# First layer of a mixture: the last 64-row products of two neighbouring chunks in the two halves of the array

**Trace summary.** The page is one execution under the profiler, slowest core; times in us unless marked ns, Lnnn a source line. Parts: engine busy times, 40 slices in busy tenths (PEclk is TensorE's granted clock), DMA queues, the critical chain, the costliest instruction groups (busy, mean ns, idle before and its releaser), DMA issues.

```text
span 642.9 us, 10004 instructions
## 1 busy us (share of the span) xinstructions
PE 587.1 (91%) x3580; PEld 520.5 (81%) x3580; DVE 394.3 (61%) x815; ACT 354.0 (55%) x630; POOL 173.5 (27%) x256
## 2 busy tenths in 40 slices
PE   5798887799689888899999999999999999999997
PEld 4767566567567777879999999997768899999996
DVE  0383674545756667454967766745664886677655
ACT  0172553223366777655766776645462677667751
POOL 3000000100146775521000000000113868869000
PEclk9998897687979998699999999999999999999999
DMA  9982000360224900000834432110010733233001
GB/s 280 352 254 93 1 0 1 118 228 0 65 54 104 233 0 1 1 23 15 198 101 108 108 104 85 55 46 1 2 23 1 200 115 104 71 79 80 1 1 33
DMA packets 38549, 53.65 MB, mean 83 GB/s; under 512 B 4458, under 2 KB 30072, under 8 KB 38364
## 3 DMA queue, kind: packets, MB, share of 16 engines
q1 hardware_dynamic: 36188, 51.44, 28.3%
q10 hardware_dynamic: 2032, 1.63, 1.1%
q0 software_dynamic: 288, 0.04, 0.0%
HBM read 50.47 MB, written 3.67 MB: 84 GB/s over the span
## 4 chain that ended last, share of the span: by engine, by line
PE 68%; DVE 15%; ACT 5%; DMA 3%; issue 3%; POOL 3%; SPq 1%; ACTq 1%; DVEq 0%; POOLq 0%
PE P L801 21%; PE P L760 20%; PE P L1856 2%; DMA patches<-in_patches 2%; PE P L2048 2%; PE P L1925 2%; PE P L434 2%; DMA raw<-in_w 1%; PE P L2056 1%; PE P L1968 1%; POOL rstd L338 1%; DVE stats L313 1%; PE P L2199 1%; PE P L2008 1%; POOL pt_lo L1035 1%
## 5 line engine op out<-in xcount | busy, mean ns | idle before, releaser
L566 ACT ACTIVATE gelus<-P,b1now 128x334 f32<-128x334 f32 x192 | 102.1, 540 | 88.7 <-PE P L760 86.9
L801 PE MATMUL P<-hid_hi,w_parts 128*128 128x334 f32 x576 | 122.1, 321 | 0.6 <-DVE hid_lo L705 0.6
L699 DVE TENSOR_TENSOR gelus<-gelus,cwB 128x668 f32<-128x668 f32 x84 | 71.1, 854 | 63.4 <-ACT gelus L566 63.3
L338 POOL TENSOR_TENSOR rstd<-varr,neghalf 128x3 f32<-128x3 f32 (+1 forms) x22 | 18.2, 828 | 320.1 <-DVE varr L319 320.0
L801 PEld LDWEIGHTS P<-hid_hi,w_parts 128*128 128x128 f32 x576 | 96.3, 192 | 3.1 <-issue 1.6
L801 PE MATMUL P<-hid_lo,w_parts 128*128 128x334 f32 x384 | 91.2, 319 | 0.0
L705 DVE TENSOR_TENSOR hid_lo<-gelus,hid_hi 128x668 fp32r<-128x668 f32 x93 | 74.5, 850 | 2.3 <-ACT hid_hi L573 2.2
L573 ACT ACTIVATE hid_hi<-gelus 128x668 fp32r<-128x668 f32 x96 | 67.6, 754 | 11.0 <-DVE gelus L699 11.0
L1035 POOL TENSOR_TENSOR pt_lo<-pt,pt_hi 128x668 fp32r<-128x668 f32 (+1 forms) x36 | 59.2, 1644 | 37.5 <-ACT pt_hi L1201 37.3
L801 PEld LDWEIGHTS P<-hid_lo,w_parts 128*128 128x128 f32 x384 | 66.5, 192 | 0.0
L760 PE MATMUL P<-x_hi,w1a_hi 128*128 128x334 f32 x192 | 62.0, 323 | 1.6 <-ACT gelus L566 1.6
(11 more groups left out here) (313 smaller groups left out, 1076.6 us busy)
## 6 DMA issues: line engine op xcount, KB each, us to landing
raw<-in_w SPq DMA_DIRECT2D x16, 576.0 KB, 5.9
raw<-in_w SPq DMA_DIRECT2D x16, 384.0 KB, 3.7
raw<-in_w SPq DMA_DIRECT2D x32, 192.0 KB, 4.8
cwB<-cw_rows SPq DMA_DIRECT2D x28, 167.0 KB, 3.1
k_group<-k_start SPq DMA_DIRECT2D x3, 1002.0 KB, 7.1
patches<-in_patches SPq DMA_DIRECT2D x2, 1280.0 KB, 12.1
vst<-v_start SPq DMA_DIRECT2D x1, 2304.0 KB, 10.2
wqkv<-in_qkv_w SPq DMA_DIRECT2D x1, 1536.0 KB, 14.2
```

Source lines behind the costliest of these rows:

```text
L338: nc.gpsimd.tensor_tensor(rstd[:, t], varr[:, t], neghalf[:, t], ALU.pow).then_inc(s("ln_rstd"), 1)
L566: nc.scalar.activation(gelus[b][:, c, :], P[:, (6 * b + c) % 4, 0:NP], ACT.Gelu if moe == 0 else ACT.Gelu_apprx_tanh, bias=b1now[par][:, c ...
L699: nc.vector.tensor_tensor(both, both, weight.unsqueeze(1).broadcast_to([128, 2, NP]), ALU.mult).then_inc(s("moe_scaled"), 1)
L801: last = nc.tensor.matmul(dst, w, x_, start=False, stop=(done and n >= 3 and c == HC - 1))
```

**Starting point.**

| what | value |
|---|---|
| runs | 645.75 us median (640.49, 645.75, 646.01) |
| profiled execution | 644.87 us, span 642.9 us |
| TensorE busy | 587.1 us, 91% of the span |
| TensorE weight loads busy | 520.5 us, 81% |
| VectorE busy | 394.3 us, 61% |
| ScalarE busy | 354.0 us, 55% |
| chain of waits | TensorE 68%, VectorE 15%, ScalarE 5%, DMA 3% |
| first layer (L760) on the chain | 20% |
| second layer (L801) on the chain | 21% |

**Task.**

```python
for e in range(E):                       # layer 0, E = 8
    he = jax.nn.gelu(t @ w1[e].T + b1[e], approximate=False)
    ye = he @ w2[e].T + b2[e]
    out = out + cw[:, e:e + 1] * ye
# layer 1: the same with approximate gelu
h = jax.nn.gelu(jnp.einsum('bnd,edf->bnef', x, w1) + b1)
y = jnp.einsum('bnef,efd->bned', h, w2) + b2
ffn_out = jnp.einsum('bne,bned->bnd', comb, y)
```

**Change tried.** The calls of `hidden` say which chunks they do, and `PAIRED` says which of these form pairs (all six; 0 and 1; 2 to 5; 4 and 5; of chunks 1 to 5 the last four). A chunk in a pair does its first four products as before. After the fourth product of the second chunk, the last product of each follows: `w1b` by `x_lo` for the first chunk on rows 0 to 63, and a new tile `w1c` by `x_lo` for the second on rows 64 to 127. Rows 64 to 127 of `w1b` by `x_lo`, the low by low term that the full product included, are left out for these chunks. `w1c` holds the weights of the odd chunks in its rows 64 to 127; ScalarE writes it with a copy of 64 x 384 elements per expert, ahead of that of `w1b`. It shares its place with `b2s`, which is lengthened from 40 to 128 partitions. The other terms, the waits on the gelus and the number of products stay.

```diff
+PAIRED = {(0, 1, 2, 3, 4, 5): (0, 1, 2, 3, 4, 5), (0, 1): (0, 1), (2, 3): (2, 3), (4, 5): (4, 5), (2, 3, 4, 5): (2, 3, 4, 5),
+          (0,): (), (1,): (), (2,): (), (3,): (), (1, 2, 3, 4, 5): (2, 3, 4, 5)}
...
-        b2s = sb("b2s", [32 + EXPERTS, 2, B2_COLS])
+        b2s = sb("b2s", [128, 2, B2_COLS])
+        w1c = nc.alloc_sbuf_tensor_at("w1c", [128, 2, HID // 2], F32R, offset=nc.lookup_mloc(b2s).addr)
...
             for n in which:
+                if n == 1:
+                    nc.scalar.activation(w1c[64:128, par, :].rearrange("p (c f) -> p c f", f=128),
+                                         raw1[par][64:128, 1, :].rearrange("p (c two f) -> p c two f", two=2, f=128)[:, :, 1, :], ACT.Copy)
                 nc.scalar.activation(*pairs[n], ACT.Copy).then_inc(s("w_hi"), 1)
...
+                alone = c not in PAIRED[chunks]
                 terms = ((w1a_hi, x_hi, 0), (w1a_hi, x_lo, 0), (w1a_lo, x_hi, 0), (w1b, x_hi, 1), (w1b, x_lo, 1))
-                for n, (w, x_, k) in enumerate(terms):
+                for n, (w, x_, k) in enumerate(terms if alone else terms[:4]):
                     last = nc.tensor.matmul(P[:, (6 * b + c) % 4, 0:NP], w[par][:, f], x_[:, k, cols], start=(n == 0), stop=(n == 4))
-                last.then_inc(s("moe_h1"), 1)
+                if alone:
+                    last.then_inc(s("moe_h1"), 1)
+                elif c % 2 == 1:
+
+                    up = slice(64, 128)
+                    nc.tensor.matmul(P[:, (6 * b + c - 1) % 4, 0:NP], w1b[par][0:64, (c - 1) * 128:c * 128], x_lo[0:64, 1, cols],
+                                     start=False, stop=True).then_inc(s("moe_h1"), 1)
+                    nc.tensor.matmul(P[:, (6 * b + c) % 4, 0:NP], w1c[up, par, c // 2 * 128:(c // 2 + 1) * 128], x_lo[up, 1, cols],
+                                     start=False, stop=True).then_inc(s("moe_h1"), 1)
```

More of the change, by code:

```diff
@@ L745, in turned_y, with hidden @@
                     (slice(0, TXT), slice(first + 2, first + 3), P[0:TXT, Y_BANKS[b][1], 0:C].unsqueeze(1)))
-        def hidden(pe, moe, e, par, b, chunks=range(HC)):
+        def hidden(pe, moe, e, par, b, chunks=tuple(range(HC))):
             cols = slice(b * NP, (b + 1) * NP)
```

**Forecast.** TensorE was taken as the limit in both mixtures. 645.75 - 12.4 us of saved slots + 1.0 us of copies = 634.4, stated as 635 us for some start offset, with a range of 630.5 to 641.5.

**Effect.** New time over old: 1.035, so slower.

The kernel after the change takes 667.4 us in the median (665.2 to 669.2) against 645.8 us: the ratio is 1.035, with a 95% interval of 1.029 to 1.042. The prediction was 635 us.

A forecast was written before the change was run, and what follows sets the result against it.

The forecast's parts named there:

- share one slot of TensorE: Last two products of a pair: if they stream together, nine slots in place of ten, saving 0.153 us per pair.
- 81 of the 92 pairs: Pairs taken to lie on the chain, the rest in each mixture's first expert: 81 x 0.153 = 12.4 us off.
- 1 us of copies: Added ScalarE copy per expert: idle time in the steady part, about 0.5 us twice on the chain at first experts.
- start offset between the two halves: Between a pair's two 64-row products: some offset, for which the sum of 634.4 us was stated as 635.
- the prediction's rival: In pairs: halves do not overlap, size changes drain 0.05 us twice each, 9 us, plus copies: about 655 us; chance 0.05.
- a bank held for four more products: A pair's first bank, held for four more products: costs nothing, as four banks rotate.
- 80 products of 32 rows in 2.3 us: Small tiles elsewhere in the kernel: one starts every 29 ns, each lasts 322 ns, taken as showing that tiles stream together.

**Why the prediction was wrong.**

The idea was that the last products of two neighbouring chunks (a pair), 64 rows each, would share one slot of TensorE (the 0.153 us from one product of 334 columns to the next), that 81 of the 92 pairs lie on the chain of waits, and that 81 slots, 12.4 us, would fall away for 1 us of copies: 635 us. Measured were 667.4 us, against 645.8 us before.

**The main cause.** Each change between products on the full 128-row array and products on a 64-row tile costs about 0.20 us of TensorE's time, and each pair makes two of them. The load of the weights behind such a change starts together with its own product (the load path is idle for 0.20 us going in and 0.17 us coming out), where loads otherwise start a whole product ahead. What inside the engine holds it back no run shows. A pair saves one slot of 0.153 us and pays 2 x 0.20 us, so it loses 0.24 us. The 21 stretches of three pairs between the second layers of the two steady parts take 63 x 0.244 = 15.4 us of the 20.2 us between the two profiled spans. The other 4.8 us lie in the other stretches, with 29 more pairs, the copies, and other granted clocks; they are not split further. With full-array products in the very same order the steady pace was the old one, 9.19 us from second layer to second layer against 9.18 before and 9.89 with the pairs.

**The step that failed.** The sum counted slots only and put the changes between full and half array at nothing, without a reason; its one allowance was 0.6 us for a start offset between the two halves, and there was none. The change stood only in the prediction's rival, which gave a slower kernel a chance of 0.05, and there it was taken as 0.05 us, a figure that rests on no row. It measured 0.20 us, four times that. With it the prediction's 81 pairs on the chain give 81 x (0.40 - 0.153) = 20.0 us more, plus 1 us of copies: 667 us, an estimate that comes close to the 667.4 us measured; all 92 pairs would give 669.5 us. The other half of that rival, that the halves would not overlap, did not come true.

**Side by side was right.** The two halves started at the same 373.65 us, although they write the same output partitions of two banks. When the pair was done twice in a row, the second pair added only 0.16 us for two products. With both halves in the same rows, where they cannot share a slot, a pair cost 0.39 us more than before, and side by side 0.24: some 0.14 us of the expected 0.153 per pair were really saved. The Trainium skill, page "TensorE: Matmul & The Clock Gate", section "Part 3: Packing small matmuls — row/col tiling", has a start distance of about 4 ns between products on different tiles; the trace agrees as far as its steps of 10 ns go: both at 373.65.

**Number of changes, not of small products.** With each half behind the four other products of its own chunk, so four changes and none side by side, the kernel took 725.2 us and a pair cost 0.78 us more than before: 0.196 per change. With both halves one behind the other in the lower rows it took 673.8 us, and a pair cost 0.39 us more: two changes, nothing saved. The second load there was not late. It started at 373.89 us, beside a product that had started at 373.78 in the same rows; so loads do run ahead between products of one tile size, and are held back where the size changes. The Trainium skill, page "TensorE: Matmul & The Clock Gate", section "Step-by-step: what each phase is for", has two ways for a load to run ahead: into row groups that do not conflict, or into a background weight buffer. The second fits the loads in the same rows; that no load runs ahead across a change between 128-row and 64-row products is what these runs show.

**Not the number of rows.** With the last product on 96 rows, by itself in each chunk, the products kept their distance of 0.15 us, and the kernel took 654.4 us in one run.

**The copy and the order.** The prediction had the copy of 0.5 us on the chain twice, 1 us. The copy took 0.52 us and delayed the chain by 0.66 us at the start of the second mixture; ahead of the first it stands on the chain with 0.42 us. With full-array products in the order of the pairs the ratio to the kernel before was 1.011 with the copy and 0.996 without it. The chain shows only some 1.1 us of that; the granted clock was lower in most of the runs with the copy, and at an equal clock they were some 1 to 4 us above the kernel before. Why the clock was lower is open. That a bank held for four more products costs nothing was right within what 0.996 (0.992 to 1.001) can tell.

**What the profile before showed already.** An attention stage of the kernel before does two products of 128 rows, two of 64 rows, and so on in turn (L2078, 192 columns). From 204.0 to 206.3 us, at a granted clock of 1.00, its weight loads are:

```profile
204.00 0.34 PEld L2078 LDWEIGHTS P<-wva,xf 128*128 128x128 f32 x2
204.57 0.29 PEld L2078 LDWEIGHTS P<-wva,xf 64*128 64x128 f32 x2 [0.23 <-issue]
205.09 0.30 PEld L2078 LDWEIGHTS P<-wva,xf 128*128 128x128 f32 x2 [0.23 <-issue]
205.61 0.29 PEld L2078 LDWEIGHTS P<-wva,xf 64*128 64x128 f32 x2 [0.23 <-issue]
206.13 0.30 PEld L2008 LDWEIGHTS P<-k_group,q_group 128*128 128x128 f32 x2 [0.23 <-issue]
```

At each change of size the loads are idle for 0.23 us, and two products take 0.52 us. Eight products of 96 rows and 192 columns in a row (L2068, from 235.64 us, also at full clock) took 1.32 us, so 0.33 us for two:

```profile
235.64 1.32 PE P L2068 x8
```

The difference is 0.19 us per change, and it stood in the trace that the prediction was made from. The row that the prediction took instead, 80 products of 32 rows in 2.3 us, stands in a stretch where small tiles follow small tiles: it showed the gain of tiles and could not show the price of coming and going.

**What to carry to other kernels.**

Small tiles of the array run side by side, but going from full products to 64-row tiles and back costs about 0.4 us here, some two and a half slots of 334 columns; so two half products that save one slot lose. By these figures a block would need at least three pairs between two changes to win; that is an estimate, and no run here tried such a block. Count the changes of tile size along the order of products before counting the slots saved. A row that shows a mechanism at work in a stretch of its own says nothing about its entry and exit: look for a place in the profile where both kinds stand in turn.

**What the runs showed of the hardware that was not expected.**

- A change between full-array and 64-row products costs 0.19 to 0.20 us, about half of it before and half of it behind the first product on the new tile size. With both halves in the lower rows the distances were 0.24 us (into the first half), 0.26 us (behind it), and the same coming back, against 0.153 us.
- From one 64-row product to the next the load runs ahead even in the same rows: with both halves in rows 0 to 63 the second load started 0.15 us ahead of its product and 0.11 us behind the start of the first.
- In turn with products of 128 rows, products of 96 rows kept the distance of 0.15 us, and their loads were not late.
